# A causal attention kernel: the last block of stage two reordered, and value products in batches of four key tiles

**Trace summary.** One profiled execution on the slowest core, in us unless ns is written; L12 is line 12 of the kernel. 1 busy time (PEld: TensorE's weight loads), 2 busy tenths in 40 slices (PEclk: granted clock), 3 DMA queues, 4 the chain that ended last, 5 costly groups with the idle time before them and its releaser, 6 DMA issues. The chain is left out here.

```text
span 987.1 us, 17014 instructions
## 1 busy us (share of the span) xinstructions
PE 857.9 (87%) x5944; PEld 577.2 (58%) x5944; DVE 662.7 (67%) x1574; ACT 428.6 (43%) x624; POOL 236.6 (24%) x279
## 2 busy tenths in 40 slices
PE   4689989898858989887898899999998999999997
PEld 3578788687836878764644444544444544444445
DVE  5653846647577575746356786788887788888823
ACT  3331322323033232312235553567665566666773
POOL 3742734525144232411101110010100110101011
PEclk9799999999859999998758995999999999999998
DMA  9000000000131121240121221121101211121001
GB/s 309 1 0 2 0 2 0 1 1 1 45 105 65 64 78 60 91 146 31 64 76 48 67 66 33 56 66 43 59 17 43 67 35 54 42 83 34 18 2 43
DMA packets 26241, 49.81 MB, mean 50 GB/s; under 512 B 3312, under 2 KB 12272, under 8 KB 25376
## 3 DMA queue, kind: packets, MB, share of 16 engines
q1 hardware_dynamic: 26160, 48.72, 15.5%
HBM read 33.77 MB, written 14.81 MB: 49 GB/s over the span
## 5 line engine op out<-in xcount | busy, mean ns | idle before, releaser
L1181 DVE TENSOR_REDUCE mxp<-bank 128x1 f32<-128x512 f32 x384 | 243.7, 684 | 48.1 <-PE bank L745 46.9
L931 ACT ACTIVATE pr<-pairA 128x1024 f32<-128x1024 f32 (+1 forms) x160 | 150.5, 941 | 154.7 <-PE pairA L765 153.0
L785 PE MATMUL bank<-pr,vv 128*32 128x256 f32 (+1 forms) x2304 | 174.6, 392 | 0.9 <-ACT cxT L941 0.9
L1323 POOL TENSOR_SCALAR_AFFINE_SELECT pr<-pr 128x256 f32<-128x256 f32 x128 | 51.2, 408 | 440.3 <-ACT pr L931 440.0
L931 ACT ACTIVATE pr<-pairB 128x1024 f32<-128x1024 f32 (+2 forms) x160 | 136.2, 851 | 13.8 <-PE pairB L765 12.7
L1186 DVE CUSTOM_DVE_ANT_0 junk<-bank,cmask 128x128 bf16<-128x128 f32 (+3 forms) x256 | 116.6, 486 | 22.8 <-PE bank L745 22.3
L785 PEld LDWEIGHTS bank<-pr,vv 128*32 128x32 f32 x2304 | 68.0, 113 | 66.9 <-issue 30.9
L745 PE MATMUL bank<-ks_late,qs_late 48*128 48x512 f32 (+2 forms) x200 | 70.7, 416 | 11.0 <-DVE mxp L1181 6.8
L745 PE MATMUL bank<-ks_late,qs 48*128 48x512 f32 (+3 forms) x176 | 61.4, 405 | 10.1 <-DVE mxp L1181 6.4
L1280 POOL TENSOR_TENSOR hT<-hr,hT 128x512 fp32r<-128x512 f32 x36 | 46.4, 1291 | 95.8 <-ACT hT L852 95.8
L745 PE MATMUL bank<-ks,qs 48*128 48x512 f32 (+3 forms) x160 | 57.5, 442 | 13.1 <-DVE mxp L1181 7.2
(11 more groups left out here) (168 smaller groups left out, 1494.3 us busy)
## 6 DMA issues: line engine op xcount, KB each, us to landing
scr_q<-qks SPq DMA_DIRECT2D x24, 256.0 KB
scr_k<-qks SPq DMA_DIRECT2D x24, 256.0 KB
ks_late<-scr_k SPq DMA_DIRECT2D x10, 392.0 KB
qs<-scr_q SPq DMA_DIRECT2D x34, 96.0 KB
qs_late<-scr_q SPq DMA_DIRECT2D x30, 96.0 KB
ks<-scr_k SPq DMA_DIRECT2D x8, 294.0 KB
ks_late<-scr_k SPq DMA_DIRECT2D x8, 294.0 KB
ks<-scr_k SPq DMA_DIRECT2D x6, 392.0 KB
```

The lines of the kernel that those rows point to most:

```text
L785: mm = pe.matmul(bank[0][32 * c:32 * c + 32, lo - hf * 2 * P:2 * P], vv[:, kt, 2 * p + e, :], pr[:, g % 4, e, lo:(hf + 1) * 2 * P], start= ...
L931: act.activation(pr[:, g % 4, :, off:], gu[g % 2][:, :, off:], ACT.Exp, scale=QK_SCALE)\
L1181: dve.tensor_reduce(to, scores[:], AX_X, ALU.max).then_inc(S["mx_red"], 1)
L1323: pool.affine_select(out=square, in_=square, compare_op=ALU.is_ge, fill=0.0, base=0, pattern=[[0, 2], [1, P]], channel_multiplier=-1).then ...
```

**Starting point.**

| | before |
|---|---|
| median of 3 runs | 983.58 us |
| lowest to highest | 983.1 to 991.06 us |
| the profiled execution's own time | 988.86 us |
| its span in the profile | 987.1 us |
| mean granted TensorE clock | 0.929 of full speed |
| PE busy | 857.9 us (87%) |
| DVE busy | 662.7 us (67%) |
| ACT busy | 428.6 us (43%) |
| POOL busy | 236.6 us (24%) |

**Task.**

```python
# layer 0: linear attention with a gate, and a gated FFN with one routed expert
xn = layernorm(x)
x = x + attn0(xn) + ffn0(xn)
# layer 1: causal softmax attention with latent keys and values, and a ternary FFN
xn = layernorm(x)
q = xn @ W_q.T
c = xn @ W_dkv.T
k, v = c @ W_uk.T, c @ W_uv.T
scores = where(later_key, -inf, q @ k.T)       # per head, 2048 x 2048
attn = softmax(scores / sqrt(16)) @ v
g = (xn @ gate_w.T) * gate_s
u = (xn @ up_w.T) * up_s
x = x + attn @ W_o.T + b_o + ((silu(g) * u) @ down_w.T) * down_s
```

**Change tried.**

- The `pv` steps are issued in batches of four key tiles instead of two, once more than four wait. The probabilities have eight buffers instead of four; the four new ones lie where stage two has its tiles, so the exponential waits for the end of stage two at the fifth score step.
- The steps of stage two's last block have an order of their own. Its down product is done one token tile at a time (`dn` on TensorE, `da` on VectorE, which adds it to the residual) in the banks of stage three.
- The maxima of the first three (j, p), two before, are taken ahead: four before each `f1`, and two after each `dn` and `da`. The stacks of queries and keys of four (j, p) instead of three are loaded within stage two.
- The turn of a finished context (`ct`) follows one batch after its copy instead of two, and at the very end the remaining products are finished (j, p) by (j, p).

```diff
--- before.py
+++ after.py
@@ -50,10 +50,13 @@
 NEG = -1e30
 RIGHT = "right"
 LEAD = 16
-LAG = 3
-CT_LATER = 2
-EARLY = 3
-AHEAD = 2
+LAG = 4
+BATCH = 4
+PROBS = 8
+RING = ("mx", "mt", "ct", "fa", "fb", "dn")
+CT_LATER = 1
+EARLY = 4
+AHEAD = 3
 STAGED = 16 * 6
 NSTK = 6
 QUARTERS = 4
@@ -119,6 +122,10 @@
     plan = [("xb2", 0), ("xT", 0, 0), ("w2", 0), ("xT", 0, 1), ("w2", 1), ("w2", 2), ("w2", 3), ("w2s",), ("w2p", 5), ("w2", 4)]
     for b in range(NB):
         nxt = chain(b + 1) if b + 1 < NB else dict.fromkeys(chain(0), [])
+        if b == NB - 1:
+            plan += [("q", b, 0), ("f1", b, 0), ("q", b, 1), ("st", b, 0), ("c", b), ("f1", b, 1), ("f1", b, 2), ("v", b, 0),
+                     ("f1", b, 3), ("k", b, 0), ("f1", b, 4), ("k", b, 1), ("st", b, 1), ("f1", b, 5), ("v", b, 1)]
+            break
         plan += [("q", b, 0)] + nxt["qT"]
         if b == 0:
             plan += [("w2d",), ("w2", 6), ("w2p", 7)]
@@ -128,8 +135,8 @@
         plan += [("st", b, 1)] + nxt["oT'"] + [("f1", b, 5)] + nxt["wo"] + nxt["wo'"] + [("v", b, 1)]
         if b == NB - 2:
             plan += [("ld", *s) for s in STEPS[:EARLY]]
-        plan += [("d1", b, 0)]
-        plan += nxt["xT"] + [("d1", b, 1)] + nxt["xT'"]
+        if b < NB - 1:
+            plan += [("d1", b, 0)] + nxt["xT"] + [("d1", b, 1)] + nxt["xT'"]
     return plan
 
 
@@ -170,7 +177,7 @@
     maxima, ends, begins, turn = [], [], [], []
     for n, s in enumerate(steps):
         begins.append(len(maxima))
-        if n < NSTK:
+        if n < EARLY:
             maxima.append(("ld", *s))
         for u, unit in enumerate((i, c, e) for i in range(TPB) for c in range(s[0] + 1) for e in range(2)):
             maxima.append(("mx", *s, *unit))
@@ -200,7 +207,7 @@
         count = TPB * (s[0] + 1)
         for kt in range(count):
             goal = min(len(maxima), max(goals.pop(0), ends[n] + LEAD))
-            loaded = n + NSTK - (n > 0)
+            loaded = n + NSTK - 1 if n else EARLY + kt // TPB
             if loaded < len(steps):
 
                 goal = min(goal, begins[loaded])
@@ -212,15 +219,18 @@
             plan.append(("sxd" if kt >= TPB * s[0] else "sx", *s, kt))
             if kt == count - 1 and n > 0 and n - 1 + NSTK < len(steps):
                 plan.append(("ld", *steps[n - 1 + NSTK]))
+            elif n == 0 and kt in (TPB - 1, 2 * TPB - 1):
+                plan.append(("ld", *steps[EARLY + kt // TPB]))
             units(goal)
             products.append(("pv", *s, kt))
-            if kt % 2 and len(products) > LAG:
+            if kt % BATCH == BATCH - 1 and len(products) > LAG:
                 batch += 1
                 plan += turns
                 turns.clear()
-                both = [products.pop(0), products.pop(0)]
-                plan += both
-                _, j, p, last_kt = both[1]
+                several = products[:BATCH]
+                del products[:BATCH]
+                plan += several
+                _, j, p, last_kt = several[-1]
                 ready = [x for t, x in extras if t <= batch][:2]
                 plan += ready
                 del extras[:len(ready)]
@@ -230,7 +240,18 @@
                     if p == PAIRS - 1:
                         extras += [(batch + CT_LATER, (kind, j, i)) for i in range(TPB) for kind in ("fa", "fb")]
     final = steps[-1][0]
-    plan += turns + products + [("cx", *steps[-1])] + [x for _, x in extras] + [("ct", *steps[-1]), ("fa", final, 0)]
+    plan += turns
+    while len(products) > TPB:
+        plan += products[:TPB]
+        _, j, p, _ = products[TPB - 1]
+        plan.append(("cx", j, p))
+        extras.append((batch, ("ct", j, p)))
+        del products[:TPB]
+        plan += [x for _, x in extras if x[0] == "ct" and x[1:] != (j, p)]
+        extras = [x for x in extras if x[1][0] != "ct" or x[1][1:] == (j, p)]
+    plan += [x for _, x in extras if x[0] == "ct"]
+    extras = [x for x in extras if x[1][0] != "ct"]
+    plan += products + [("cx", *steps[-1])] + [x for _, x in extras] + [("ct", *steps[-1]), ("fa", final, 0)]
     for i in range(TPB):
         plan += [("fa", final, i + 1)] * (i + 1 < TPB) + [("fb", final, i)]
     return plan
@@ -243,32 +264,26 @@
 
 
     plan2, plan3 = stage2_plan(), stage3_plan()
-    loads = [("ld", *s) for s in STEPS[:NSTK]]
+    loads = [("ld", *s) for s in STEPS[:EARLY]]
     first = [s for s in plan3 if s[0] in ("sx", "sxd")][:TPB]
     plan3 = [s for s in plan3 if s not in loads + first]
     cut = plan3.index(("mx", *STEPS[AHEAD], 0, 0, 0))
     head = [s for s in plan3[:cut] if s[0] in ("mx", "mr", "mt")]
-    plan3 = [s for s in plan3 if s not in head]
     b = NB - 1
 
     def take(n):
         return [head.pop(0) for _ in range(min(n, len(head)))]
 
 
-    hooks = [("q", b, 1), ("f1", b, 0), ("f1", b, 1), ("f1", b, 2), ("c", b), ("v", b, 0), ("f1", b, 3), ("k", b, 0),
-             ("f1", b, 4), ("k", b, 1), ("f1", b, 5), ("v", b, 1)]
     plan = []
     for s in plan2:
-        if s == ("d1", b, 0):
-            plan += first[:2]
-        if s == ("d1", b, 1):
-            plan += first[2:]
+        if s[:2] == ("f1", b):
+            plan += take(4)
         plan.append(s)
-        if s in hooks:
-            plan += take(3)
-        if s == ("v", b, 1):
-            plan += take(len(head))
-    return stage1_plan() + plan + loads[EARLY:] + plan3
+    plan += take(4) + first[:2]
+    for i in range(TPB):
+        plan += [("dn", b, i)] + take(2) + [("da", b, i)] + take(2) + first[2:] * (i == 1)
+    return stage1_plan() + plan + [s for s in plan3 if s not in plan]
 
 
 SIGNALS3 = {
@@ -276,6 +291,8 @@
     "mx": [("mx_done", 1), ("mx_red", 1)],
     "mr": [("m_all", 1)],
     "mt": [("m_turned", 1), ("m_neg", 1)],
+    "dn": [("down2_done", 1)],
+    "da": [("ffn_added", 1)],
     "sx": [("s_done", 1), ("p_exp", 1)],
     "sxd": [("s_done", 1), ("p_exp", 1), ("p_masked", 1)],
     "pv": [("pv_done", 1)],
@@ -379,7 +396,7 @@
         s12.close()
         early = ExitStack()
         ks01 = sb("ks01", [P, 2, T], F32R, early, RIGHT)
-        qs02 = sb("qs02", [P, 3, BLK], F32R, early, RIGHT)
+        qs_early = sb("qs_early", [P, 4, BLK], F32R, early, RIGHT)
         cmask = sb("cmask", [P, BLK], F32, early, RIGHT)
         junk = sb("junk", [P, 2, BLK], BF16, early, RIGHT)
         mT = sb("mT", [2 * TPB, 2, P], F32R, early, RIGHT)
@@ -388,7 +405,7 @@
 
         pr = sb("pr", [P, 4, 2, BLK], F32, early, RIGHT)
         ks_late = sb("ks_late", [P, 4, T], F32R, s23)
-        qs_late = sb("qs_late", [P, 3, BLK], F32R, s23)
+        qs_late = sb("qs_late", [P, 2, BLK], F32R, s23)
 
         ks = [ks_late[:, i, :] for i in range(4)] + [ks01[:, 0, :], ks01[:, 1, :]]
 
@@ -397,7 +414,9 @@
             n = TURN[j, p]
             return ks[(n - QUARTERS) % NSTK] if n >= QUARTERS else ks01[:, n % 2, tiles(n // 2, 2 * BLK)]
 
-        qs = [qs02[:, i] for i in range(3)] + [qs_late[:, i] for i in range(3)]
+        qs = [qs_early[:, i] for i in range(4)] + [qs_late[:, i] for i in range(2)]
+        pr_late = sb("pr_late", [P, 4, 2, BLK], F32, s23)
+        prs = [pr[:, i] for i in range(4)] + [pr_late[:, i] for i in range(4)]
         cxT = sb("cxT", [P, 2, 2 * P], F32, s23)
         rden = sb("rden", [P, 2, 2, 4], F32, s23)
         cx = sb("cx", [P, 2, TPB, D], F32, s23)
@@ -442,8 +461,8 @@
                 wait(eng, name, last(kinds))
 
         def stage2_over(eng):
-            for name, kinds in (("nat_done", "d1"), ("nat_free", "d1"), ("col_lo", "k"), ("T2_hi", "xT"), ("T2_lo", "xT"),
-                                ("h2_hi", "f1"), ("h2_lo", "f1"), ("o_gate", "out")):
+            for name, kinds in (("nat_done", "v"), ("nat_free", "v"), ("col_lo", "k"), ("T2_lo", "xT"),
+                                ("h2_lo", "f1"), ("down2_done", "dn"), ("o_gate", "out")):
                 wait(eng, name, last(kinds))
             for which in range(2):
                 eng.wait_ge(S[f"staged{NB - 1}{which}"], STAGED)
@@ -486,7 +505,8 @@
 
         bank_free = {"T": "T_lo", "qT": "T2_lo", "oT": "T2_lo", "xT": "T2_lo", "proj": "z_done", "down": "res_done",
                      "out": "nat_free", "wo": "nat_free", "v": "nat_free", "d1": "nat_free",
-                     "mx": "mx_red", "mt": "m_neg", "ct": "cx_norm", "fa": "fin_lo", "fb": "fin_sum"}
+                     "mx": "mx_red", "mt": "m_neg", "ct": "cx_norm", "fa": "fin_lo", "fb": "fin_sum",
+                     "dn": "ffn_added"}
 
 
         banks_of, before_in_bank = {}, {}
@@ -513,7 +533,8 @@
         def wait_bank(pe, step):
 
             for user in before_in_bank[step]:
-                wait(pe, bank_free[user[0]], user)
+                done = ("da", *user[1:]) if user[0] == "dn" else user
+                wait(pe, bank_free[user[0]], done)
 
         block = ctx.enter_context(nc.Block())
 
@@ -572,7 +593,7 @@
                         wait(sp, "T2_done", ("qT", NB - 1, 1))
                         wait(sp, "o_gate", last("out"))
```

(31 more changed lines are left out.)

**Forecast.** TensorE was taken to bound stage three (45.65 of 50 us busy, full clock), VectorE close behind. Batches -8, boundary -8, costs +2: 983.6 - 8 - 8 + 2 = about 969 us, 8 times in 10 between 952 and 985 us.

**Outcome.**

| | before | after |
|---|---|---|
| median | 983.75 us (4 runs) | 1141.49 us (4 runs) |
| lowest to highest | 983.1 to 991.06 us | 1141.0 to 1142.43 us |
| span in the profile | 987.1 us | 1140.7 us |
| mean granted TensorE clock | 0.929 | 0.82 |
| PE busy | 857.9 us | 988.1 us |

What follows compares the result with a forecast made beforehand.

Steps and rivals of the forecast that it cites:

- 8 us from longer batches: Stage three: halving 160 batches to 80 saves 12 us of filling and draining, about 4 us given back; net 8 us.
- 8 us from a better passage from stage two to stage three: From 450 to 480 us: the new order acts on 9.6 us of gaps and lost clock; about 8 us back.
- strongest way to a slower kernel: Each long batch: VectorE and ScalarE run dry, TensorE waits 0.3 us; 24 us, about 992 us; slower by over 1%: 0.11.
- waits for these maxima in stage three: Maxima waiting for banks while VectorE empties its three in a 1.9 us batch: to grow by about 4 us in all.
- costs of 2 to 3 us: Exponential's wait for stage two's end and later loads, 1 to 2 us; deeper backlog of products, about 1 us at the end.
- term for filling and draining: Each batch in stage three: about 0.15 us of filling and draining; 80 fewer batches save 12 us.

**Why the prediction was wrong.**

The forecast was 969 us, a gain of 8 us from longer batches and 8 us from a better passage from stage two to stage three. The time is 1141.49 us.

**The main cause is TensorE's clock.** With value products in batches of four key tiles, the granted clock from 500 us on fell from 0.94 to 0.74. By the time times the share not granted, an estimate, that costs 641 x 0.26 - 487 x 0.06 = 138 us, of 154 us in the profiled span. With the batches put back to two, and with them only the number of products that wait and the turn of a context, the kernel took 987.87 us with the clock at 0.98 (1.00 from 650 to 900 us); with the batches of four alone in the kernel before, it took 1121.37 us with the clock at 0.72 from 650 to 900 us.

**How it comes about.** From 500 us on TensorE has mainly two kinds of work: dense value products of 128 rows, four at a time side by side, and score matmuls of 48 and 49 rows, which VectorE paces, as it takes 0.68 us for a full tile's maxima; these are the thin work. From 650 to 900 us the thin work between two dense batches lasts 1.8 us in the median and 3.5 us at most with batches of two, and the clock holds 1.00 (2.4 GHz). With batches of four it lasts 4.9 us in the median and 7.4 us at most. In the timeline from 780 to 855 us the clock falls in the second half of a thin stretch or as the dense batch starts, and the batch then runs at 1.2 GHz: 3.57 us instead of 1.86. The clock is back mostly as the batch ends, for the thin stretch, which makes little use of it, since VectorE sets its pace. With VectorE's reductions over full tiles cut from 0.68 to 0.42 us, by taking half of the columns, the kernel with long batches took 1031.28 us at a clock of 0.87; with added matmuls of 48 rows in the thin stretches it took 1105.44 us, faster than without them, at 0.84. Each of the two was run once.

The Trainium skill, "TensorE: Matmul & The Clock Gate", section "A second HAM failure mode: psum-queue depth-cycling", tells of a kernel whose short waits between groups of matmuls, while it turns through PSUM banks, made the clock go up and down. The trace agrees in that the clock goes up and down here with short waits only: TensorE's longest from 600 to 1000 us is 0.7 us, it is busy 234.77 of 250 us, and the clock is at 0.71. But the waits by themselves don't tell the two kernels apart: from 600 to 1000 us the maxima's matmuls wait 14.0 us for VectorE's reductions of full tiles in the kernel before and 9.4 us in the changed one, and it is the kernel before that holds 1.00 from 650 to 900 us.

**The step that failed** is the one that took a longer batch for a matter of filling, draining and waits alone. The prediction asked whether VectorE and ScalarE would run dry, and its strongest way to a slower kernel was 0.3 us of waiting in each batch, 24 us. They do run dry: VectorE was idle for 105.9 us ahead of the full tiles' maxima, before for 48.1. But TensorE didn't wait more for them in return: its waits for these maxima in stage three, which were to grow by about 4 us, fell from 20.3 to 17.1 us. The clock was read at the passage between the stages alone, where it stood at 0.66 and 0.79, and taken as 1.0 in stage three because it was 1.0 there before. That the change moves the dense work apart, and what this does to the clock, wasn't asked: the sum has no term for the clock in stage three. (The sum, 983.6 - 8 - 8 + 2, is 969.6 us, with costs of 2 to 3 us taken at their low end; beside a miss of 172 us this plays no part.)

**What held.** The term for filling and draining was right in size: at full clock a batch of two key tiles took 1.00 us until the next matmul and one of four 1.86 us, so 0.14 us are saved for each pair of batches joined, where 0.15 us were put down. For 80 batches that is 11 us, an estimate; no run shows it in the time, as every kernel with long batches had the low clock for part of the time. The Trainium skill, "TensorEngine Tiling (Array Packing)", section "Key Properties", says that changing the tiling mode drains TensorE; the 0.14 us are in line with it, though the trace doesn't tell such a drain from the rest of a batch's start and end.

**The passage between the stages** was mis-read too. The new order was to win back about 8 us of 9.6 us of gaps and of the clock lost between them. The wait of the `v` products for banks of maxima (5.1 us) did go. But the down product in four steps, each followed by two maxima, made four waits of 1.6 us for the residual's addition (6.3 us, before 0.4), and the waits for the `v` banks grew from 1.3 to 4.7 us: with the batches put back to two, all waits of TensorE from 440 to 540 us add up to 22.3 us, before to 15.5. The first value product starts at 514.5 us instead of 497.7 us, and no more maxima are done by then, 40 in both kernels. Stage three regains most of those 17 us, and the profile shows it at a higher clock: 0.98 in place of 0.86 from 550 to 650 us. Why it is higher there stays open, and so does how often the kernel before has the low stretch of its profiled execution, which took 988.86 us with a median of 983.75. The kernel with batches of two ends 0.41% above the kernel before (0.14 to 0.68%), so all of the change but the batches is about +4 us, not -8 us. Beside long batches it is 20 us (1121.37 us without it, 1141.49 with it).

**Open:** how a narrow matmul and an idle gap compare in what the clock responds to. Added matmuls with 48 rows raised it to 0.84 and with 128 rows to 0.90, but the latter also took more of TensorE's time. The length of the thin stretches alone doesn't set it: with the added matmuls of 128 rows they were longer than without, 5.7 us in the median and 8.4 us at most from 650 to 900 us, and the clock was higher. Neither was the batch changed without the number of products that wait and the turn of a context, which go with it in every kernel here.

**What to carry to other kernels.**

Before grouping matmuls into longer runs, ask what the stretches between the runs will look like: if they hold only narrow matmuls that another engine paces, TensorE's clock can fall in each of them and the dense run then pays double, as here 3.57 us for 1.86. Interleave dense work finely with paced work, and take a granted clock of 1.00 in the profile as a property of that order, not of the kernel. When a change makes every matmul of a stretch slower at the same busy share, read the clock before the waits.

**What was unexpected of the hardware.**

- The clock fell with TensorE busy for over 90% of the time (234.77 of 250 us at a clock of 0.71) and with no wait longer than 0.7 us in the 400 us from 600 us on; the kernel before, busy for 229.14 us of 250, held 1.00. The busy share doesn't tell the two apart; the order of the work does.
- More work made the kernel faster: some 310 added matmuls of 48 rows and 512 columns took 36 us off, 1141.49 to 1105.44 us.
- Such a matmul with 128 rows occupied TensorE for 0.43 us at full clock; the same with 48 rows ran beside other matmuls of 48 or 49 rows, two of them starting together at 803.55 us.
